# A graph layer's row gathers: one chunk in 32 fetched row by row on the SyncE and ScalarE DMA queues

## The chip, the cores and the metric

The kernel runs on one core of a Trainium2 chip. A core has TensorE for matrix products, VectorE and ScalarE for elementwise work, GpSimd, and SyncE, which here only issues DMAs. Each has its own instruction stream; they meet through semaphores. The metric is the time of one execution on the device, in microseconds (us), lower being better. The kernel before has a median of 539.93 us over three runs (538.55 to 540.23).

## The reference

`x` has 3125 nodes of 256 values. There are 50000 edges, sorted by destination, each with a source, a destination and one of 8 types. Each type has its own 256 x 256 weight. The layer sums the messages of a node's edges, normalises each of the 256 columns over all nodes, adds `x`, and normalises each row.

```
all_h = jnp.einsum('ni,rio->nro', h, weight)
msg = all_h[src, rel]
agg = jax.ops.segment_sum(msg, dst, num_segments=h.shape[0])
mean = jnp.mean(agg, axis=0)
var = jnp.mean(jnp.square(agg - mean), axis=0)
out = (agg - mean) * jax.lax.rsqrt(var + BN_EPS) * gamma + beta
...
x = _layernorm(x + out, axis=-1)
```

## The kernel before

The kernel sums source rows per destination and type first and multiplies by the weights afterwards. The edges are cut into 391 chunks of 128 (`CHUNKS`). For each chunk GpSimd issues one indirect DMA (`gather`, L281 to L284) that brings the 128 source rows, 1 KB each, into one of 16 slots of `rows`. VectorE builds a 0/1 matrix `select` (L529) that says to which of 16 neighbouring nodes and 8 types each edge belongs. TensorE multiplies the two (`sum_chunk`, L739 to L747) into one of four PSUM slots, `sums`, and VectorE adds that to a ring buffer of node sums, `ring` (`add_window`, L535).

Sixteen chunks are a phase and one row of 128 nodes, a tile. There are 23 phases (`PHASES`) in a hardware loop and a remainder of 23 chunks (`REST`) written out. Within a phase TensorE also carries out the weight product of an earlier tile, in 32 steps (`project`, L713) that are spread behind the chunks from the third on. ScalarE copies its result to `agg_t` (L349) and clears the tile's ring part (L393). VectorE folds the margin of the ring at each phase's start (L546, L548), having loaded sixteen column positions into registers (L557).

The index lists come from ScalarE: it converts four columns of `source` to `staged` (L346), a quarter of the sixteen at a time (`PARTS` is 4), and does that for the next phase as soon as the four chunks that used the same slots have been multiplied (`stage_next`, L379 to L382). GpSimd waits for `stage_loaded[h]` and issues four gathers (L299 to L304). So GpSimd may run ahead of TensorE, up to the slots not yet free. The semaphore `multiplied` counts chunks, with 16 added at the start so that the first waits pass.

SyncE loads edges, weights and, once the sixteenth gather has landed, `x` in two pieces (L256 to L259). Until the outputs are ready at the end it has no further work. After the last chunk and projection come the normalisation over nodes, the addition of `x`, the row normalisation and the stores.

Of the kernel before, what the change touches and what calls it, by code (L numbers as in the profile page):

```python
# [25 lines left out]
I32 = mybir.dt.int32  # L26
# [4 lines left out]
P = 128  # L31
NODES, DIM, RELS, EDGES = 3125, 256, 8, 50000
# [39 lines left out]
POOL_NORMS, DVE_NORMS = (12, 16, 17, 19, 21), (23, 24)  # L72
ROW_SLOTS = 4


def build(nc, x, src, dst, rel, weight, gamma, beta, out):
    with ExitStack() as ctx:
        def sb(name, shape, dt=F32):
            return ctx.enter_context(nc.sbuf_tensor(name, shape, dt))

        def sem(name):
            return ctx.enter_context(nc.semaphore(name))
# [16 lines left out]
        place = sb("place", [1, TABLE], I32)  # L99
        staged = sb("staged", [P, PARTS, PART], I32)  # L100
        rows = sb("rows", [P, PHASE, DIM])
        lattice = sb("lattice", [P, RELS, WINDOW])
        lattice_tile = sb("lattice_tile", [P, RELS, P])
        select = sb("select", [P, SEL_SLOTS, RELS, WINDOW])
# [46 lines left out]
        first_staged = sem("first_staged")  # L151
        stage_loaded = [sem(f"stage_loaded{h}") for h in range(PARTS)]
        gathered = [sem(f"gathered{k}") for k in range(PHASE)]
        selected = sem("selected")
        multiplied = sem("multiplied")
        window_added = sem("window_added")
# [72 lines left out]
        def wait_normed(eng, first, end):  # L229

            for done, tiles in ((normed, act_norms), (pool_normed, POOL_NORMS), (dve_normed, DVE_NORMS)):
                if any(first <= t < end for t in tiles):
                    eng.wait_ge(done, sum(t < end for t in tiles))

        block = ctx.enter_context(nc.Block())


        @block.sync
        def _(sp):

            with nc.allow_non_contiguous_dma(reason="512 values"):
                sp.dma_start(staged[:, 0, :], src[0:PART * P].rearrange("(k e) -> e k", e=P)).then_inc(first_staged, 16)
            load_blocks(sp, dst_rows, dst, dst_in)
            load_blocks(sp, rel_rows, rel, rel_in)
            sp.wait_ge(padded, 1)
            load_rest(sp, dst_rows, dst, dst_in)

            sp.dma_start(dst_rows[last_full:REST_CHUNKS, FULL_BLOCKS, LAST_EDGES:P],
                         dst[EDGES - (P - LAST_EDGES):EDGES].rearrange("(a b) -> a b", a=1)).then_inc(dst_in, 16)
            load_rest(sp, rel_rows, rel, rel_in)  # L250
            sp.dma_start(w_sb[:, :, :, :], weight.rearrange("r (h p) o -> p r h o", p=P)).then_inc(weight_in, 16)
            with nc.allow_non_contiguous_dma(reason="256 values each"):
                sp.dma_start(gamma_t[:, :], gamma.rearrange("(h p) -> p h", p=P)).then_inc(affine_in, 16)
                sp.dma_start(beta_t[:, :], beta.rearrange("(h p) -> p h", p=P)).then_inc(affine_in, 16)
            full = (TILES - 1) * P
            sp.wait_ge(gathered[PHASE - 1], 16)  # L256
            sp.wait_ge(padded, 2)
            sp.dma_start(z[:, 0:TILES - 1, :], x[0:full, :].rearrange("(t p) f -> p t f", p=P)).then_inc(x_in, 16)
            sp.dma_start(z[0:LAST_NODES, TILES - 1, :], x[full:NODES, :]).then_inc(x_in, 16)  # L259

            for first, end in SETS:
                rows_end = min(end, TILES - 1)
                wait_normed(sp, first, rows_end)
                sp.dma_start(out[first * P:rows_end * P, :].rearrange("(t p) f -> p t f", p=P),
                             z[:, first:rows_end, :]).then_inc(stored, 16)
            wait_normed(sp, TILES - 1, TILES)
            sp.dma_start(out[full:NODES, :], z[0:LAST_NODES, TILES - 1, :]).then_inc(stored, 16)
            sp.wait_ge(stored, 16 * (len(SETS) + 1))
# [3 lines left out]
        def _(pool):  # L272
# [23 lines left out]
            pool.wait_ge(flag_ready, 1)  # L296
            bad = pool.value_load(violations[0:1, 0:1], min_val=0, max_val=1)
            with pool.If(bad < 1):
                with pool.Fori(1, PHASES) as i:  # L299
                    for h in range(PARTS):  # L300

                        pool.wait_ge(stage_loaded[h], i + 1)
                        pool.sem_inc(part_started, 1)
                        gather_part(h, PART)  # L304
                for n in range(-(-REST // PART)):
                    pool.wait_ge(stage_loaded[n % PARTS], PHASES + 1 + n // PARTS)
                    gather_part(n % PARTS, min(PART, REST - n * PART))
# [24 lines left out]
        def _(act):  # L332
# [15 lines left out]
            def copy_agg(o, column, count, done):  # L348
                act.activation(agg_t[:, o, bass.ds(column, count)], proj[:, o, 0:count], ACT.Copy).then_inc(done, 1)  # L349
# [28 lines left out]
            with act.If(bad < 1):  # L378
                def stage_next(i, h):  # L379

                    act.wait_ge(multiplied, (i + 1) * PHASE + (h + 1) * PART)
                    stage(h, (i + 1) * PHASE + h * PART)  # L382

                with act.Fori(0, PHASES) as i:
                    for h in range(PARTS):
                        stage_next(i, h)
                        if h == 1:
                            act.wait_ge(projected[0], i + 1)
                            copy_agg(0, (i - 1 + PAD_TILES) * P, P, agg_copied[0])

                    act.wait_ge(projected[1], i + 1)
                    copy_agg(1, (i - 1 + PAD_TILES) * P, P, agg_copied[1])
                    act.activation(ring[:, :, :, bass.ds(((i + RING_TILES - 1) & (RING_TILES - 1)) * P, P)],  # L393
                                   zeros[:, None, None, :].to_broadcast([P, HALVES, RELS, P]),
                                   ACT.Copy).then_inc(tile_cleared, 1)
                for n in range(PARTS, -(-REST // PART)):
                    stage_next(PHASES, n % PARTS)
                for i in range(PHASES, TILES + 1):
                    for o in range(HALVES):
                        act.wait_ge(projected[o], i + 1)  # L400
                        copy_agg(o, (i - 1 + PAD_TILES) * P, P, agg_copied[o])
                        if (i, o) == (TILES, 0):
                            batch_norm(0)
# [288 lines left out]
        def _(pe):  # L692
# [43 lines left out]
            pe.wait_ge(flag_ready, 1)  # L736
            bad = pe.value_load(violations[0:1, 0:1], min_val=0, max_val=1)
            with pe.If(bad < 1):
                def sum_chunk(c, k, phase):  # L739
                    pe.wait_ge(gathered[k], (phase + 1) * 16)  # L740
                    pe.wait_ge(selected, c + 1)
                    pe.wait_ge(window_added, c + 1)
                    for h in range(HALVES):
                        last = pe.matmul(sums[:, k % SUM_SLOTS, h * P:(h + 1) * P], rows[:, k, h * P:(h + 1) * P],  # L744
                                         select[:, k % SEL_SLOTS, :, :].rearrange("p r n -> p (r n)"),
                                         start=True, stop=True)
                    last.then_inc(multiplied, 1)  # L747

                pe.wait_ge(tile_cleared, 2)
                pe.wait_ge(ring_cleared, 2)  # L750
                with pe.Fori(0, PHASES) as i:
                    for k in range(PHASE):
                        sum_chunk(i * PHASE + k, k, i)
                        if k == FOLD_LAG:
                            pe.wait_ge(margin_folded, i + 1)
                        project(((i + RING_TILES - 1) & (RING_TILES - 1)) * P, steps_behind(k, FOLD_LAG, PHASE),
                                [(agg_copied[o], i + 1) for o in range(HALVES)], projected)
                start = LAST_AT + FOLD_LAG
                for k in range(REST):
                    c = PHASES * PHASE + k  # L760
                    sum_chunk(c, k % PHASE, PHASES + k // PHASE)
                    if k == FOLD_LAG:
                        pe.wait_ge(window_added, c - FOLD_LAG + SUM_SLOTS)
                    if FOLD_LAG <= k < start:
                        project((TILES - 3) % RING_TILES * P, steps_behind(k, FOLD_LAG, start),
                                [(agg_copied[o], PHASES + 1) for o in range(HALVES)], projected)
                    if k == start:
                        pe.wait_ge(window_added, c - FOLD_LAG + SUM_SLOTS)
                    if k >= start:
                        project((TILES - 2) % RING_TILES * P, steps_behind(k, start, REST),  # L770
                                [(agg_copied[o], PHASES + 2) for o in range(HALVES)], projected)
                pe.wait_ge(margin_folded, PHASES + 1)
                project((TILES - 1) % RING_TILES * P, range(STEPS),
                        [(agg_copied[o], PHASES + 3) for o in range(HALVES)], projected)
# [73 lines left out]
```

## Time and profile before

| | |
|---|---|
| median of three runs | 539.93 us |
| profiled execution: span, first to last instruction | 538.8 us |
| TensorE busy (matmul) | 450.7 us, 84% |
| GpSimd busy | 380.9 us, 71% |
| VectorE busy | 310.5 us, 58% |
| ScalarE busy | 100.3 us, 19% |
| indirect gathers | 391, mean 951 ns |
| DMA traffic | 60.53 MB, mean 112 GB/s |

The profile comes from one execution, whose span is 1.1 us under the median of the runs. An engine is busy while an instruction of its own runs; instructions on registers, semaphores and DMA issues of SyncE and ScalarE are not counted as busy but appear under the names SPq and ACTq, the engines' queues. A gather on GpSimd is counted. "PE" is TensorE, "PEld" its weight loads, "DVE" VectorE, "ACT" ScalarE, "POOL" GpSimd. On TensorE one float32 product appears as two matmul rows, so a chunk's two products are four.

### The profile page before, as it was taken

Reading aid. Unit: us, or ns where it says so; the run is one execution under the profiler, and the core shown is the slowest. Engines: PE = TensorE matmul, PEld = TensorE weight load, DVE = VectorE, ACT = ScalarE, POOL = GpSimd, SP = SyncE. Lnnn points to the kernel's source line nnn. Section 1 sums busy time; section 2 is a strip of 40 time slices with the busy share of each in tenths; the row PEclk is TensorE's granted clock in tenths of the full one; section 3 lists DMA queues with packets and bytes.
Section 4 is the critical chain, followed back from the end, with each engine's and each line's share of the span. In section 5 each row is a group of like instructions: output and inputs, shape, how many; then the busy total and the mean of one; then the engine's idle time right before and its main releaser. Section 6 shows DMA issues by size and latency. Waiting matters only on the chain.

```text
span 538.8 us, 12106 instructions
## 1 busy us (share of the span) xinstructions
PE 450.7 (84%) x3338; PEld 411.7 (76%) x3338; DVE 310.5 (58%) x1009; ACT 100.3 (19%) x210; POOL 380.9 (71%) x410
## 2 busy tenths in 40 slices
PE   2888988988988988988988988988988888999681
PEld 1888977877887877877877887877777777889670
DVE  7566655565555555565565565465465565465484
ACT  6022022022022022022012112111111111100353
POOL 6777777777777777777777777777777777775301
PEclk9999999998989999999998988999999998999997
DMA  8494333333333333333333333333333333333024
GB/s 244 119 298 148 107 100 104 107 106 102 104 107 103 103 106 107 104 102 105 107 104 103 105 107 104 102 106 107 102 103 106 107 103 103 107 108 89 5 70 169
DMA packets 29524, 60.53 MB, mean 112 GB/s; under 512 B 7532, under 2 KB 17000, under 8 KB 29512
## 3 DMA queue, kind: packets, MB, share of 16 engines
q0 software_dynamic: 18768, 51.27, 32.7%
q1 hardware_dynamic: 10330, 8.90, 5.2%
q10 hardware_dynamic: 414, 0.20, 0.1%
q8 instruction: 7, 0.11, 0.1%
q14 instruction: 5, 0.04, 0.0%
HBM read 57.15 MB, written 3.20 MB: 112 GB/s over the span
## 4 chain that ended last, share of the span: by engine, by line
POOL 38%; PE 25%; issue 22%; DVE 7%; DVEq 3%; ACT 1%; DMA 1%; POOLq 0%; ACTq 0%
POOL rows L282 38%; PE sums L744 13%; PE proj L713 11%; DVEq L557 2%; DVE ring L535 1%; DVE ln_stats L647 1%; ACT z L437 1%; DVE ring L546 1%; DMA rows<-in_x,staged 1%; DVE ring L548 1%; DVE select L529 1%; DVE z L642 1%; DVEq L546 0%; PE proj L815 0%; PE proj L732 0%
## 5 line engine op out<-in xcount | busy, mean ns | idle before, releaser
L282 POOL DMA_INDIRECT rows<-in_x,staged x391 | 371.8, 951 | 121.4 <-issue 115.5
L744 PE MATMUL sums<-select,rows 128*128 128x128 f32 x1564 | 267.9, 296 | 62.7 <-DVE select L529 31.6
L744 PEld LDWEIGHTS sums<-select,rows 128*128 128x128 f32 x1564 | 213.6, 198 | 98.0 <-issue 49.5
L535 DVE TENSOR_TENSOR ring<-ring,sums 128x256 f32 x391 | 165.1, 422 | 159.2 <-PE sums L744 155.2
L713 PE MATMUL proj<-ring,w_sb 128*128 (+1 forms) x1664 | 250.5, 282 | 0.7 <-DVE ring L548 0.7
L713 PEld LDWEIGHTS proj<-ring,w_sb 128*128 128x128 f32 x1664 | 221.9, 198 | 0.9 <-DVE ring L548 0.9
L529 DVE TENSOR_SCALAR select<-lattice,key 128x128 f32<-128x128 f32 x391 | 119.9, 307 | 9.2 <-DVE ring L548 5.8
L346 ACT ACTIVATE staged<-source 128x4 int32 (+1 forms) x97 | 19.7, 205 | 345.1 <-PE sums L744 345.0
L393 ACT ACTIVATE ring<-zeros 128x2048 f32 x23 | 43.9, 1910 | 0.0
L546 DVE TENSOR_TENSOR ring<-ring (+1 forms) x24 | 10.3, 427 | 39.4 <-issue 39.4
L349 ACT ACTIVATE agg_t<-proj 128x128 f32 (+1 forms) x52 | 14.4, 277 | 68.6 <-PE proj L713 68.6
L504 DVE BATCH_NORM_STATS2 stats<-agg_t (+2 forms) x56 | 13.4, 280 | 5.1 <-ACT agg_t L349 5.0
L327 POOL TENSOR_SCALAR z<-z,ln_rs,ln_shift 128x256 f32<-128x256 f32 x5 | 2.8, 559 | 16.3 <-DVE ln_shift L665 16.3
L322 POOL TENSOR_SCALAR agg_t<-agg_t,bn_scale,bn_shift 128x640 f32<-128x640 f32 (+1 forms) x6 | 5.3, 898 | 11.2 <-DVE bn_shift L518 11.2
L824 PE MATMUL sums<-ident,agg_t 128*128 128x128 f32 x32 | 5.7, 286 | 4.2 <-DVEq L636 3.0
L824 PEld LDWEIGHTS sums<-ident,agg_t 128*128 128x128 f32 x32 | 4.0, 147 | 4.8 <-issue 3.1
L647 DVE BATCH_NORM_STATS2 ln_stats<-z 128x6 f32<-128x256 f32 x16 | 6.5, 408 | 1.9 <-PE proj L822 1.9
L548 DVE TENSOR_SCALAR ring<-zeros 128x256 f32 (+1 forms) x24 | 7.0, 293 | 0.8
L642 DVE TENSOR_TENSOR z<-z,sums 128x256 f32<-128x256 f32 x16 | 6.5, 406 | 1.0 <-PE sums L824 1.0
L437 ACT ACTIVATE z<-z,ln_shift,ln_rs 128x256 f32<-128x256 f32 x10 | 5.8, 594 | 2.4 <-DVE ln_shift L665 2.4
L696 PE MATMUL turned<-ident,src_f 128*128 128x128 f32 (+1 forms) x4 | 1.1, 387 | 5.8 <-ACT src_f L340 5.8
L696 PEld LDWEIGHTS turned<-ident,src_f 128*128 128x128 f32 (+1 forms) x4 | 0.7, 204 | 6.1 <-issue 6.1
(78 smaller groups left out, 71.2 us busy)
## 6 DMA issues: line engine op xcount, KB each, us to landing
rows<-in_x,staged POOLq DMA_INDIRECT x391, 2.7
z<-in_x SPq DMA_DIRECT2D x1, 3072.0 KB
w_sb<-in_L_gnn_weight SPq DMA_DIRECT2D x1, 2048.0 KB
out<-z SPq DMA_DIRECT2D x3, 640.0 KB
out<-z SPq DMA_DIRECT2D x1, 512.0 KB
out<-z SPq DMA_DIRECT2D x1, 384.0 KB
out<-z SPq DMA_DIRECT2D x1, 256.0 KB
src_rows<-in_src ACTq DMA_DIRECT2D x1, 192.0 KB
```

Of the source, the lines that this page charges most:

```text
L282: pool.indirect_dma_start(out=rows[:, slot, :], out_offset=None, in_=x[:, :], in_offset=bass.IndirectOffsetOnAxis(ap=indices, axis=0)).the ...
L346: act.activation(staged[:, h, :], source[:, bass.ds(column, PART)], ACT.Copy).then_inc(stage_loaded[h], 1)
L349: act.activation(agg_t[:, o, bass.ds(column, count)], proj[:, o, 0:count], ACT.Copy).then_inc(done, 1)
L393: act.activation(ring[:, :, :, bass.ds(((i + RING_TILES - 1) & (RING_TILES - 1)) * P, P)], zeros[:, None, None, :].to_broadcast([P, HALVES ...
L504: return dve.bn_stats(stats[:, o, bass.ds(slot, 1), :], agg_t[:, o, bass.ds(column, count)])
L529: dve.tensor_scalar(select[:, k % SEL_SLOTS, :, :], lattice[:, :, :], key[:, bass.ds(c, 1)], None, ALU.is_equal).then_inc(selected, 1)
L535: dve.tensor_tensor(ring[:, :, :, bass.ds(at, WINDOW)], ring[:, :, :, bass.ds(at, WINDOW)], sums[:, k % SUM_SLOTS, 0:DIM].rearrange("p (h ...
L546: dve.tensor_tensor(to, to, of, ALU.add).then_inc(margin_added, 1)
L548: dve.tensor_scalar(of, zeros[:, None, None, 0:WINDOW].to_broadcast([P, HALVES, RELS, WINDOW]), 0.0, None, ALU.add).then_inc(margin_folded, 1)
L642: dve.tensor_tensor(z[:, t, :], z[:, t, :], row_slot(t), ALU.add).then_inc(z_ready, 1)
L713: last = pe.matmul(proj[:, o, 0:P], w_sb[:, r, h, o * P:(o + 1) * P], ring[:, h, r, bass.ds(at, P)], start=(m == 0), stop=(m == STEPS // 2 ...
L744: last = pe.matmul(sums[:, k % SUM_SLOTS, h * P:(h + 1) * P], rows[:, k, h * P:(h + 1) * P], select[:, k % SEL_SLOTS, :, :].rearrange("p r ...
```

## The change

The 23 phases are treated as eleven pairs and one single. In each pair the last chunk (chunk 31 of 32) is no longer gathered into slot 15 of `rows`. Its 128 rows go to a new buffer `single_rows`, one DMA per row with an address from a register: rows 0 to 95 are issued by SyncE, rows 96 to 127 by ScalarE, eight after each of its four stagings in the first phase of the pair. The sources are loaded from a new tensor `single_src`, 16 (SyncE) or 8 (ScalarE) at a time, into registers. SyncE starts a pair's rows when the last chunk of the pair before has been multiplied. TensorE's loop now holds two phases, and its 32nd chunk waits for `sp_fetched` and `act_fetched`.

```diff
 
+PAIRS = PHASES // 2
+PAIR = 2 * PHASE
+SP_ROWS, ACT_ROWS = 96, 32
+ROW_LOAD = 16
...
+        def fetch_rows(eng, kind, j, first, count, done):
+
+            _, sources = nc.values_load_multi_w_load_instructions(
+                single_src[0:1, bass.ds(j, 1), first:first + count].rearrange("a j e -> a (j e)"), engines=(kind,),
+                min_val=0, max_val=NODES - 1, skip_runtime_bounds_check_because="sources are rows of x")
+            for e in range(count):
+                eng.dma_start(single_rows[first + e:first + e + 1, :], x[bass.ds(sources[e], 1), :]).then_inc(done, 16)
...
+            sp.dma_start(single_src[:, :, :], src[0:PAIRS * PAIR * P].rearrange(
+                "(a j s) -> a j s", a=1, j=PAIRS)[:, :, (PAIR - 1) * P:PAIR * P]).then_inc(single_in, 16)
             full = (TILES - 1) * P
             sp.wait_ge(gathered[PHASE - 1], 16)
             sp.wait_ge(padded, 2)
             sp.dma_start(z[:, 0:TILES - 1, :], x[0:full, :].rearrange("(t p) f -> p t f", p=P)).then_inc(x_in, 16)
             sp.dma_start(z[0:LAST_NODES, TILES - 1, :], x[full:NODES, :]).then_inc(x_in, 16)
+            sp.wait_ge(single_in, 16)
+            sp.wait_ge(flag_ready, 1)
+            bad = sp.value_load(violations[0:1, 0:1], min_val=0, max_val=1)
+            with sp.If(bad < 1):
+                with sp.Fori(0, PAIRS) as j:
+
+                    sp.wait_ge(multiplied, j * PAIR + PHASE)
+                    for first in range(0, SP_ROWS, ROW_LOAD):
+                        fetch_rows(sp, mybir.EngineType.SP, j, first, ROW_LOAD, sp_fetched)
...
-                with pool.Fori(1, PHASES) as i:
+                with pool.Fori(0, PAIRS) as j:
                     for h in range(PARTS):
 
-                        pool.wait_ge(stage_loaded[h], i + 1)
+                        pool.wait_ge(stage_loaded[h], 2 * j + 2)
+                        pool.sem_inc(part_started, 1)
+                        gather_part(h, PART - (h == PARTS - 1))
+                    for h in range(PARTS):
+
+                        pool.wait_ge(stage_loaded[h], 2 * j + 3)
                         pool.sem_inc(part_started, 1)
                         gather_part(h, PART)
...
-                with act.Fori(0, PHASES) as i:
+                def run_phase(i, j=None):
                     for h in range(PARTS):
                         stage_next(i, h)
                         if h == 1:
                             act.wait_ge(projected[0], i + 1)
                             copy_agg(0, (i - 1 + PAD_TILES) * P, P, agg_copied[0])
+                        if j is not None:
+
+                            n = ACT_ROWS // PARTS
+                            fetch_rows(act, mybir.EngineType.Activation, j, SP_ROWS + h * n, n, act_fetched)
 
                     act.wait_ge(projected[1], i + 1)
                     copy_agg(1, (i - 1 + PAD_TILES) * P, P, agg_copied[1])
                     act.activation(ring[:, :, :, bass.ds(((i + RING_TILES - 1) & (RING_TILES - 1)) * P, P)],
                                    zeros[:, None, None, :].to_broadcast([P, HALVES, RELS, P]),
                                    ACT.Copy).then_inc(tile_cleared, 1)
+
+                act.wait_ge(single_in, 16)
+                with act.Fori(0, PAIRS) as j:
+                    run_phase(2 * j, j)
+                    run_phase(2 * j + 1)
+                run_phase(PHASES - 1)
...
-                def sum_chunk(c, k, phase):
-                    pe.wait_ge(gathered[k], (phase + 1) * 16)
+                def sum_chunk(c, k, gathers, pair=None):
+                    if pair is None:
+                        pe.wait_ge(gathered[k], gathers * 16)
+                    else:
+                        pe.wait_ge(sp_fetched, (pair + 1) * (SP_ROWS * 16))
+                        pe.wait_ge(act_fetched, (pair + 1) * (ACT_ROWS * 16))
                     pe.wait_ge(selected, c + 1)
                     pe.wait_ge(window_added, c + 1)
                     for h in range(HALVES):
-                        last = pe.matmul(sums[:, k % SUM_SLOTS, h * P:(h + 1) * P], rows[:, k, h * P:(h + 1) * P],
+                        half = slice(h * P, (h + 1) * P)
+                        last = pe.matmul(sums[:, k % SUM_SLOTS, half],
+                                         rows[:, k, half] if pair is None else single_rows[:, half],
                                          select[:, k % SEL_SLOTS, :, :].rearrange("p r n -> p (r n)"),
                                          start=True, stop=True)
                     last.then_inc(multiplied, 1)
...
-                with pe.Fori(0, PHASES) as i:
+                def run_phase(i, last_slot_gathers, pair=None):
                     for k in range(PHASE):
-                        sum_chunk(i * PHASE + k, k, i)
+                        if k < PHASE - 1:
+                            sum_chunk(i * PHASE + k, k, i + 1)
+                        else:
+                            sum_chunk(i * PHASE + k, k, last_slot_gathers, pair)
                         if k == FOLD_LAG:
                             pe.wait_ge(margin_folded, i + 1)
                         project(((i + RING_TILES - 1) & (RING_TILES - 1)) * P, steps_behind(k, FOLD_LAG, PHASE),
                                 [(agg_copied[o], i + 1) for o in range(HALVES)], projected)
+
+                with pe.Fori(0, PAIRS) as j:
+                    run_phase(2 * j, j + 1)
+                    run_phase(2 * j + 1, None, pair=j)
+                run_phase(PHASES - 1, PAIRS + 1)
                 start = LAST_AT + FOLD_LAG
                 for k in range(REST):
                     c = PHASES * PHASE + k
-                    sum_chunk(c, k % PHASE, PHASES + k // PHASE)
+                    last_slot = k % PHASE == PHASE - 1
+                    sum_chunk(c, k % PHASE, PAIRS + 2 if last_slot else PHASES + 1 + k // PHASE)
```

In each of the pieces below L246 is the register load of the sources, L250 the row's DMA with the register operation ahead of it (ISA).

GpSimd, from the first sixteen gathers to the end of the gathers. Before:

```order
L282 DMA rows<-in_x,staged 128x256 x16
L299 UNCONDITIONAL_BRANCH
L299 ISA
L282 DMA rows<-in_x,staged 128x256 x16
L299 REGISTER_ALU
L299 COMPARE_AND_BRANCH
L282 DMA rows<-in_x,staged 128x256 x23
```

Now:

```order
L327 ISA
L310 DMA rows<-in_x,staged 128x256 x15
L335 REGISTER_ALU
L310 DMA rows<-in_x,staged 128x256 x16
L327 REGISTER_ALU
L327 COMPARE_AND_BRANCH
L310 DMA rows<-in_x,staged 128x256 x23
```

The loop's body went from 16 gathers for one phase to 31 for two, and it runs 11 times in place of 22.

SyncE, from the two loads of `x` to the first rows. Before, the stores followed directly:

```order
L258 DMA z<-in_x 128x24x256
L259 DMA z<-in_x 53x256
L264 DMA out<-z 128x5x256 x3
L264 DMA out<-z 128x4x256
```

Now (`violations` is the flag that chooses between the two paths of the kernel):

```order
L277 DMA z<-in_x 128x24x256
L278 DMA z<-in_x 53x256
L281 TENSOR_LOAD violations
L281 ISA x2
L282 COMPARE_AND_BRANCH
L283 UNCONDITIONAL_BRANCH
L283 ISA
L246 ISA
L246 TENSOR_LOAD single_src
L250 ISA
L250 DMA single_rows<-in_x 1x256
L250 ISA
```

Between the loads and the stores stands a loop of 6 register loads and 96 pairs of a register operation and a DMA.

ScalarE, at the start of its loop. Before:

```order
L384 ISA
L346 ISA
L346 ACTIVATE staged<-source 128x4
L381 REGISTER_ALU
L346 ISA
L346 ACTIVATE staged<-source 128x4
```

Now:

```order
L435 ISA
L379 ISA
L379 ACTIVATE staged<-source 128x4
L246 ISA
L246 TENSOR_LOAD single_src
L250 ISA
L250 DMA single_rows<-in_x 1x256
L250 ISA
```

Behind a staging now stand a load of eight registers and eight rows before the next staging's wait.

## Rows read from the trace of the kernel before

**Rows 1.** The page's chain that ended last, by engine and by line

```profile
POOL 38%; PE 25%; issue 22%; DVE 7%; DVEq 3%; ACT 1%; DMA 1%; POOLq 0%; ACTq 0%
```

**Rows 2.** Timeline of GpSimd (start us, us, ...), then the gather's line

```profile
251.98 0.95 POOL L282 DMA_INDIRECT rows<-in_x,staged  x1 [0.30 <-issue]
253.23 0.95 POOL L282 DMA_INDIRECT rows<-in_x,staged  x1 [0.30 <-issue]
254.48 0.95 POOL L282 DMA_INDIRECT rows<-in_x,staged  x1 [0.30 <-issue]
...
DMA to landing us min/median/max: 2.6/2.7/6.7
```

**Rows 3.** Busy time by stretch, one per phase; columns in its first row

```profile
core 0: us, PE busy (x) PEld busy (x) DVE busy (x) ACT busy (x) POOL busy (x), PEclk, DMA share, GB/s
14.00:33.30 19.30, 18.23 (x130) 17.94 (x131) 11.52 (x37) 1.10 (x5) 14.72 (x16) 1.00 0.50 153
33.30:50.00 16.70, 14.51 (x129) 14.32 (x129) 11.23 (x36) 3.25 (x7) 12.49 (x14) 1.00 0.77 246
50.00:68.30 18.30, 16.24 (x131) 16.05 (x131) 11.55 (x36) 3.25 (x7) 13.98 (x15) 0.91 0.36 104
68.30:88.30 20.00, 17.23 (x130) 15.29 (x129) 11.18 (x36) 3.24 (x7) 15.12 (x17) 1.00 0.35 103
```

**Rows 4.** Timeline of SyncE's queue at the start

```profile
2.31 0.43 SPq L200 DMA_DIRECT2D dst_rows<-in_dst  x1
2.78 0.24 SPq L201 DMA_DIRECT2D dst_rows<-in_dst  x1
3.06 0.25 SPq L248 DMA_DIRECT2D dst_rows<-in_dst  x1
3.35 0.27 SPq L200 DMA_DIRECT2D rel_rows<-in_edge_type  x1
3.66 0.25 SPq L201 DMA_DIRECT2D rel_rows<-in_edge_type  x1
3.95 0.39 SPq L251 DMA_DIRECT2D w_sb<-in_L_gnn_weight  x1
```

**Rows 5.** Timeline of ScalarE at the start, then line 393 (ns min/median/max)

```profile
2.17 0.23 ACTq L201 DMA_DIRECT2D src_rows<-in_src  x1
...
5.05 0.63 ACT L340 ACTIVATE src_f<-src_rows 128x512 f32<-128x512 int32 x1 [1.12 <-DMA src_rows<-in_src]
...
L393 ACTq FUSED_REGOPS  x23: 51/51/51, 33.6 to 469.9; - x23
```

**Rows 6.** Lines 557, 377 and 546: register loads and register operations

```profile
L557 DVEq TENSOR_LOAD <-place x23: 1097/1101/1141, 14.0 to 449.4; - x23
...
L377 ACTq TENSOR_LOAD <-violations x1: 472/472/472, 11.2 to 11.2; - x1
L377 ACTq FUSED_REGOPS  x1: 168/168/168, 11.8 to 11.8; - x1
...
L546 DVEq FUSED_REGOPS  x46: 71/102/153, 15.4 to 450.9; - x46
```

**Rows 7.** Timeline of TensorE, first phase and second phase

```profile
19.02 1.06 PE L744 MATMUL sums<-select,rows 128*128 128x128 f32 x4
...
38.31 0.61 PE L744 MATMUL sums<-select,rows 128*128 128x128 f32 x4
38.76 0.61 PE L713 MATMUL proj<-ring,w_sb 128*128 x4
39.21 0.61 PE L744 MATMUL sums<-select,rows 128*128 128x128 f32 x4
```

**Rows 8.** Timeline of SyncE's queue, the loads of x

```profile
27.77 0.37 SPq L258 DMA_DIRECT2D z<-in_x  x1
28.18 5.09 SPq L259 DMA_DIRECT2D z<-in_x  x1
```

**Rows 9.** The gather's line up to 58.8 us, then GpSimd's timeline there

```profile
L282 POOL DMA_INDIRECT rows<-in_x,staged x43: 942/949/1260, 4.3 to 57.6; - x43
...
58.82 0.95 POOL L282 DMA_INDIRECT rows<-in_x,staged  x1 [0.30 <-issue]
```

**Rows 10.** Timeline of TensorE, the last chunk and the last projection

```profile
497.10 0.66 PE L744 MATMUL sums<-select,rows 128*128 128x128 f32 x4
...
499.15 7.41 PE L713 MATMUL proj<-ring,w_sb 128*128 128x128 f32 x64 [0.73 <-DVE ring L548]
```

More of the change, by code:

```diff
@@ L101, in build @@
         rows = sb("rows", [P, PHASE, DIM])
+        single_src = sb("single_src", [1, PAIRS, P], I32)
+        single_rows = sb("single_rows", [P, DIM])
         lattice = sb("lattice", [P, RELS, WINDOW])
@@ L153, in build @@
         gathered = [sem(f"gathered{k}") for k in range(PHASE)]
+        single_in = sem("single_in")
+        sp_fetched, act_fetched = sem("sp_fetched"), sem("act_fetched")
         selected = sem("selected")
```

## The prediction

> **What bounds the kernel now.** I read the chain of waits first. GpSimd's gather line holds 38% of it and "issue", the small pauses between gathers, 22%; TensorE has 25% [rows 1]. The timeline of a steady stretch shows why: a gather starts every 1.25 us (0.95 busy, 0.30 pause) and none waits for an index list [rows 2]. Sixteen make a phase of 20.05 us. The table of stretches gives TensorE's own pace: the second phase, whose gathers had run ahead, took 16.7 us, the third 18.3, all later ones 20.0 [rows 3]. So from about 68 us on GpSimd's issue rate sets the time, and TensorE has some 3.3 us of slack per phase. The third reading decides the forecast: what SyncE pays for one small DMA [rows 4].
>
> **What the change removes.** Eleven gathers of 391. A pair of phases has 31 gathers, 31 x 1.253 = 38.85 us, in place of 40.1. If nothing else were late this is 11 x 1.253 = 13.8 us.
>
> **What one row costs its issuer.** The program shows for each row one fused register operation and one DMA. DMAs of a single contiguous piece occupied SyncE's queue for 0.24, 0.25 and 0.25 us, with starts 0.28 to 0.31 apart [rows 4]; ScalarE's took 0.23 [rows 5]. That is 0.285 with its gap. No register operation of SyncE is in the trace; ScalarE's takes 51 ns [rows 5], 0.08 with a 0.03 gap. A row is thus 0.365 us and 96 rows are 35.1. Bounds: 0.285 (the register operation costs nothing) to 0.43 (it costs 0.14 with its gap, as the slowest form on VectorE does, [rows 6]). I take 0.365, whose two parts are nearest rows.
>
> Each 16 rows need one load of 16 registers. VectorE's load of 16 took 1.10 us, ScalarE's of one 0.47 [rows 6]. I take 1.10 plus 0.12 for its address and gap, times six: 7.3 us; bounds 3.5 and 7.5. The Trainium skill (Runtime: NRT & Kernel Launch, "Instruction fetch mechanics") puts such a load at about 200 ns a register; by that estimate sixteen are 3.2 us and the total would rise by another 11 x 12.6 = 139 us. VectorE's row speaks against it, so it is not in the sum.
>
> SyncE and ScalarE issue together for 32 of the 128 rows. The six-row load took SyncE 0.43 us while ScalarE's DMA was being issued beside it, and 0.27 alone [rows 4, 5]. If two such issues exclude each other, a row of each needs 2 x 0.24 = 0.48 us in place of 0.365, 3.4 us for 32 rows. Ends are 0 and 7.7 (32 times a full 0.24); I take half of 3.4, 1.7. SyncE's work for one pair is then 35.1 + 7.3 + 1.7 = 44.1 us.
>
> **What the waits make of it.** There is one buffer of fetched rows. SyncE waits at the head of its loop for the multiplication of the pair's last chunk, and TensorE waits at the next such chunk for all 96 rows. So one round is closed: SyncE's 44.1, the landing of the last row, TensorE's multiplication, SyncE again. Landing: a gather lands 2.7 us after its start, 1.75 after its issue [rows 2]; ScalarE's last small load was waited for until 2.65 us after its issue ended [rows 5]. I take 2.1. The multiplication is 0.7 [rows 7], the release 0.1. A round takes 47.0 us, against 38.85 for GpSimd's gathers and 2 x 16.7 for TensorE. The new bound is SyncE, and the gain of 13.8 us buys nothing. Behind TensorE's wait stand its projections, VectorE's additions, and ScalarE's staging of the last four columns; GpSimd cannot start those four gathers and stops too. ScalarE's own share, 8 rows and a load of 8 registers in about 3.8 us per four chunks, comes behind each staging; staging has 12 chunks of lead, so I cost it at nothing. Without that cover it would add up to 3.8 us in each pair. The extra traffic is none: the same bytes move, in 128 rows of 1 KB.
>
> **The first round** starts late. SyncE waits for gather 15, issues the load of x at 27.8, and is held by the second piece until 33.3 [rows 8]. A register load and a branch (0.9 from the same steps on ScalarE, [rows 6]) and 44.1 + 2.9 follow: chunk 31 is done at 81.2 us, where before it was at 50. GpSimd runs out of staged columns after its 43rd gather, at 58.8 [rows 9], and stands for 22 us.
>
> **The sum**, from the span's start: 81.2 + ten rounds of 47.0 = 551.2 at chunk 351. Then 39 chunks remain. GpSimd's last 27 gathers need 34 us, TensorE's pace is slower: one phase of 16.7, plus 2.6 for slow matmuls after its long idle (the first phase took 19.3 and its groups of four 1.06 us in place of 0.61, [rows 3, 7]), plus 23 chunks of 0.45 and 64 projection steps of 0.22, with 0.9 for the fold: 25.5. That is 44.8. From the last chunk to the end the kernel before has 538.8 - 498.0 = 40.8 [rows 10], unchanged. 551.2 + 44.8 + 40.8 = 636.8, and 1.1 between the profiled span and the median of the runs (539.9): **638 us**, 18% slower.
>
> **Rivals.** (a) *SyncE keeps up and nothing changes.* It needs its work at or under 35.9 us (38.85 less 2.9), 0.298 a row. For it: the DMA alone is 0.285. Then the first round still ends near 72.2, GpSimd stands until 72.5, for 13.7 us, and the 13.8 saved are gone: 540. Against it: every register operation in the trace takes time. The Trainium skill leans this way (DMA: Bandwidth & Descriptors, "Issuing engines are not separate DMA queues": issuing costs usually little next to the transfer); here the issue of 96 rows alone is 27 us by the rows.
>
> (b) *Faster.* Small DMAs in a stream cost less than at the kernel's start, 0.20 a row with all. The work is 26.5, chunk 31 is done at 63.6, GpSimd stands for 5.1 and keeps 8.7: 531. It decides from a work of about 33 us, where the first stall falls below 12. Against it: four single DMAs, each behind another kind, all took 0.235 to 0.252.
>
> (c) *Issues on the two queues fully exclude each other*, at 7.7 a pair in place of 1.7: a round of 53, 638 + 11 x 6 = 704. For it: the slow neighbours at the start; against it: the two queues seldom step exactly together.
>
> (d) *One DMA engine takes all rows and each waits for its own completion.* The 53-row load held SyncE for 5.1 us, at most 0.10 a row, behind three megabytes [rows 8]; so a row would have to cost four times this. At 0.5 us a row the round is 60 and the time about 780.
>
> **Chances.** The forecast's mechanism (SyncE's issue sets a round of 40 to 53) 0.74; (a) 0.08; (b) 0.11; (c) 0.05; (d) 0.02. Within the first, 0.33 a row with no contention gives a round of 41.9 and 582; 0.32 with shorter register loads 39.6 and 556; 0.43 a row 53.2 and 706. The range 538 to 695 takes in (a) and leaves out (b), half of (c), (d) and the edges, some 0.18. Differences of 0.3% (1.6 us) are what this kernel's runs can tell. Faster 0.11, same 0.08, slower 0.81. The likeliest case's own range is 575 to 690.
>
> **What would show it.** Right: the start-to-start spacing of row DMAs near 0.365 on SyncE; a wait of about 10 us per pair at one sums matmul, released by the row DMAs; GpSimd idle once a pair behind a staging, 8 us on average; a first stall to about 81; pairs 47 us apart. Wrong: a spacing under 0.30, gathers at 1.25 us without pause after the first stall (then (a) or (b)), or row DMAs that grow past 0.3 us each whenever ScalarE issues (then (c)). The most fragile term is the 0.08 for the register operation and the 0.245 for the DMA, each 0.01 of which moves the time by 11 us.

## The result and the profile after

The changed kernel takes 665.45 us (median of four runs, 662.76 to 671.06) against 539.97 us. The ratio is 1.234, with a 95% interval of 1.231 to 1.238: 23% slower. The forecast was 638 us, slower, with a range of 538 to 695. The profiled execution has a span of 669.2 us. The changed kernel's runs spread over 8 us, those of the kernel before over 1.7.

The page of the changed kernel, first its chain by engine and by line, which answers [rows 1], then two groups of its costliest instructions (line, engine, operation, count | busy us, mean ns | idle time before and what ended most of it):

```profile
SPq 59%; issue 22%; PE 10%; DMA 3%; DVE 2%; POOL 2%; ACT 1%; DVEq 0%; POOLq 0%
SPq L250 46%; SPq L246 12%; PE sums L792 5%; PE proj L756 5%; POOL rows L310 2%; DMA single_rows<-in_x 2%; SPq L278 1%; DVE ln_stats L690 1%; ACT z L480 1%; DMA rows<-in_x,staged 1%; DMA staged<-in_src 0%; DVE z L685 0%; PE proj L880 0%; PE proj L873 0%; DVE ln L696 0%
...
L310 POOL DMA_INDIRECT rows<-in_x,staged x380 | 362.6, 954 | 255.2 <-ACT staged L379 147.4
...
L792 PE MATMUL sums<-select,single_rows 128*128 128x128 f32 x44 | 13.1, 454 | 176.0 <-DMA single_rows<-in_x 176.0
```

GpSimd's gathers fell from 38% of the chain to 2%, and SyncE's queue now holds 59%: the rows' DMAs (L250) and the loads of their sources (L246). TensorE waited 176 us before the eleven fetched chunks. GpSimd, which had stood only 3.3 us in all for staged index lists before, stood 147 us for them.

What SyncE and ScalarE pay for one row and for one load, from lines 250 and 246 (ns min/median/max, then first and last start), is what [rows 4 to 6] had to be stretched to:

```profile
L250 SPq FUSED_REGOPS  x1056: 37/37/43, 35.7 to 581.1; - x176
L250 SPq MOVE single_rows<-in_x x1056: 29/29/37, 35.8 to 581.2; - x176
L250 SPq DMA_DIRECT2D single_rows<-in_x x1056: 224/225/1556, 35.8 to 581.2; - x176
...
L246 SPq TENSOR_LOAD <-single_src x66: 995/1137/1151, 34.7 to 573.8; - x66
L246 ACTq FUSED_REGOPS  x44: 51/51/60, 20.0 to 553.6; - x44
L246 ACTq TENSOR_LOAD <-single_src x44: 578/722/734, 20.1 to 553.7; - x44
```

There are three instructions per row, not two. The chain of waits around the end of one round (start us, us, what) shows all its parts:

```profile
132.65 0.23 SPq L250
133.06 1.26 DMA single_rows<-in_x
134.31 0.33 issue
134.64 1.21 PE sums L792 x4
135.86 0.06 SPq L246
135.96 1.14 SPq L246
137.26 0.27 SPq L250
137.72 0.23 SPq L250
138.12 0.23 SPq L250
```

Row DMAs start 0.41 us apart. The last of round 1 (the rounds are counted from 0) starts at 133.06 and ends its issue at 133.28, the waiting multiplication starts at 134.64, and SyncE's next round at 135.86. Eleven waiting multiplications start between 84.8 and 582.8 us, ten rounds of 49.8 us.

### The profile page after: what moved, and what is told of

Read it like the earlier page. It is cut to its first block, busy times and chain, and to the rows that moved or that the text cites. A ratio compares the mean times of both kernels' runs of the same rounds, so it can differ in the third digit from the quotient of the medians.

```text
span 669.2 us, 16500 instructions
## 1 busy us (share of the span) xinstructions
PE 429.1 (64%) x3338; PEld 415.9 (62%) x3338; DVE 305.8 (46%) x1009; ACT 99.0 (15%) x211; POOL 371.7 (56%) x399
## 4 chain that ended last, share of the span: by engine, by line
SPq 59%; issue 22%; PE 10%; DMA 3%; DVE 2%; POOL 2%; ACT 1%; DVEq 0%; POOLq 0%
SPq L250 46%; SPq L246 12%; PE sums L792 5%; PE proj L756 5%; POOL rows L310 2%; DMA single_rows<-in_x 2%; SPq L278 1%; DVE ln_stats L690 1%; ACT z L480 1%; DMA rows<-in_x,staged 1%; DMA staged<-in_src 0%; DVE z L685 0%; PE proj L880 0%; PE proj L873 0%; DVE ln L696 0%
## 5 line engine op out<-in xcount | busy, mean ns | idle before, releaser
L310 POOL DMA_INDIRECT rows<-in_x,staged x380 | 362.6, 954 | 255.2 <-ACT staged L379 147.4
L792 PE MATMUL sums<-select,rows 128*128 128x128 f32 x1520 | 250.6, 294 | 40.4 <-DVE select L572 37.6
L756 PE MATMUL proj<-ring,w_sb 128*128 (+1 forms) x1664 | 256.8, 287 | 0.7 <-DVE ring L591 0.7
L792 PEld LDWEIGHTS sums<-select,rows 128*128 128x128 f32 x1520 | 216.8, 208 | 47.9 <-DVE select L572 45.5
L756 PEld LDWEIGHTS proj<-ring,w_sb 128*128 128x128 f32 x1664 | 228.4, 204 | 0.9 <-DVE ring L591 0.9
L792 PE MATMUL sums<-select,single_rows 128*128 128x128 f32 x44 | 13.1, 454 | 176.0 <-DMA single_rows<-in_x 176.0
L792 PEld LDWEIGHTS sums<-select,single_rows 128*128 128x128 f32 x44 | 10.2, 322 | 177.8 <-issue 177.8
L572 DVE TENSOR_SCALAR select<-lattice,key 128x128 f32<-128x128 f32 x391 | 116.3, 298 | 9.2 <-DVE ring L591 5.8
L430 ACT ACTIVATE ring<-zeros 128x2048 f32 (+1 forms) x23 | 43.9, 1910 | 0.0
L547 DVE BATCH_NORM_STATS2 stats<-agg_t (+2 forms) x56 | 14.4, 283 | 18.0 <-ACT agg_t L382 16.5
L355 POOL TENSOR_SCALAR agg_t<-agg_t,bn_scale,bn_shift 128x640 f32<-128x640 f32 (+1 forms) x6 | 5.3, 892 | 17.5 <-DVE bn_shift L561 17.5
```

Source lines behind the costliest of these rows:

```text
L310: pool.indirect_dma_start(out=rows[:, slot, :], out_offset=None, in_=x[:, :], in_offset=bass.IndirectOffsetOnAxis(ap=indices, axis=0)).the ...
L547: return dve.bn_stats(stats[:, o, bass.ds(slot, 1), :], agg_t[:, o, bass.ds(column, count)])
L572: dve.tensor_scalar(select[:, k % SEL_SLOTS, :, :], lattice[:, :, :], key[:, bass.ds(c, 1)], None, ALU.is_equal).then_inc(selected, 1)
L756: last = pe.matmul(proj[:, o, 0:P], w_sb[:, r, h, o * P:(o + 1) * P], ring[:, h, r, bass.ds(at, P)], start=(m == 0), stop=(m == STEPS // 2 ...
L792: last = pe.matmul(sums[:, k % SUM_SLOTS, half], rows[:, k, half] if pair is None else single_rows[:, half], select[:, k % SEL_SLOTS, :, : ...
```

## Experiments

All times are medians; ratios are against the kernel before, run on the same chip.

### Is it SyncE's issue, and by what per row?

`e1_64` and `e2_80` shift rows from SyncE to ScalarE, in ScalarE's groups of up to 12:

```diff
-SP_ROWS, ACT_ROWS = 96, 32
+SP_ROWS, ACT_ROWS = 64, 64          # e2_80: 80, 48
+ACT_A, ACT_B = [12, 12, 12, 8], [12, 8, 0, 0]   # e2_80: [12, 12, 12, 12], [0, 0, 0, 0]
...
```

> SyncE fetches 80 rows, ScalarE 48 (12 behind each staging of the first phase). Theory A: the round falls by one block, 49.8 to 41.9 us, and the first one as well: 665.5 - 11 x 7.86 = 579 us. Theory B (the landing of 128 separate rows or the contention of the queues): no change, near 665 us, or slower because ScalarE's rows meet SyncE's more often.

Measured: 591.7 us, ratio 1.092 [1.089, 1.096].

> SyncE fetches 64 rows of each single chunk and ScalarE 64 (12, 12, 12, 8 behind the stagings of the pair's first phase, 12 and 8 behind two of the second). Theory A (SyncE's issue sets the round: 7.86 us per block of 16 rows plus 2.6 us of landing, multiplication and release): a round needs 4 x 7.86 + 2.6 = 34 us, under GpSimd's 38.85, so GpSimd is the bound again; the first stall stays (chunk 31 near 69 us, GpSimd idle some 12 us) and eats most of the 13.8 us saved: about 538 us. Theory B (what costs is any DMA issued row by row, through its DMA engine or through contention of the two queues): the 128 rows cost the same wherever they are issued, time stays above 630 us.

Measured: 568.9 us, ratio 1.053 [1.050, 1.056]. Theory B, a price that follows the rows wherever they are issued, falls: moving a sixth and a third of SyncE's rows took off 74 and 97 us. But theory A's numbers were missed by 13 and 31 us. Rounds in `e1_64` were mostly 41.5 us, not under 39. In its waits (us in total, times, longest) VectorE now stands for ScalarE's copy, and TensorE for VectorE:

```profile
PEld sums L791 <- DVE select L571: 108.1, 41, 5.1
PE sums L791 <- DVE select L571: 92.8, 34, 4.9
DVE stats L546 <- ACT agg_t L383: 64.3, 13, 6.0
...
PE sums L791 <- DMA single_rows<-in_x: 24.4, 9, 15.4
```

After the first round its fetched chunk starts 9 to 10 us after SyncE's last row, but about 1.5 us after ScalarE's: SyncE no longer sets the round. It does not set that of `e2_80` either, where TensorE waits for the rows only once, in the first round, and otherwise for VectorE, in rounds of 42.5 to 45 us (the profiled execution took 599.6 us, above the median):

```profile
PE sums L791 <- DVE select L571: 115.1, 34, 6.7
...
PE sums L791 <- DMA single_rows<-in_x: 21.6, 1, 21.6
```

So these two runs show that SyncE's rows carried the time, and not what one row costs.

`e4_static` leaves the split alone and drops the register work of each row:

```diff
-eng.dma_start(single_rows[first + e:first + e + 1, :], x[bass.ds(sources[e], 1), :])
+eng.dma_start(single_rows[first + e:first + e + 1, :], x[first + e:first + e + 1, :])
```

> The row DMAs take constant addresses (rows 0 to 127 of x), so their register operations and moves are gone; the register loads stay. The sums of the single chunks are then those of other rows. Theory A1 (register work is part of the row's price, 0.14 of its 0.41 us): spacing 0.27, a block 5.6 us, a round 36.3 us, GpSimd bound with a first stall of about 14 us: 540 us. Theory A2 (the sequencer hides register work and the DMA alone is spaced 0.41 us): rounds stay at 49.8 and the time at 665 us.

Measured: 537.1 us, ratio 0.995 [0.993, 0.997]. The same 96 DMAs by the same queue into the same buffer, and 128 us are gone. Its line 250 has no register operations; the DMA itself takes a little longer:

```profile
L250 SPq DMA_DIRECT2D single_rows<-in_x x1056: 220/248/2841, 34.5 to 436.8; - x176
```

Rows start 0.290 us apart in place of 0.408, so theory A2 falls: register work is in the row's price, 0.12 us of it. But the run took away more than was meant. With the sources unused, the register loads are gone as well; no instruction of line 246 is left in its trace. SyncE's work fell from 47.2 to 28.4 us a round, not to the 33.7 that was expected (36.3 less 2.6 for the closing), and most rounds are the 38.8 to 38.9 us of GpSimd's gathers. The 128 us are thus the price of register work and loads together. What the rows' register work alone would do is not shown: with loads of 8.0 us a round put back, an estimate from these figures is 96 x 0.290 + 8.0 + 2.6 = 38.4 us, hardly under GpSimd's 38.85. The landing of many small DMAs, the buffer's closed round and the sharing of the DMA engines are all still there in `e4_static`, so none of these by itself makes the changed kernel slow.

### What the removal alone is worth

`e6_removed` leaves out the eleven gathers and fetches nothing in their place.

```diff
-fetch_rows(sp, ...)        # with its loop and wait; and the same on ScalarE
...
-run_phase(2 * j + 1, None, pair=j)
+run_phase(2 * j + 1, j + 1)
```

> The eleven gathers are gone and nothing is fetched in their place: TensorE multiplies what the slot held from an earlier gather, so the single chunks' sums are those of other rows. This is what the removal alone is worth. Theory A: GpSimd's issue rate is the bound, 11 x 1.253 = 13.8 us: 526 us. Rival (TensorE's or VectorE's own pace takes over first, or the traffic of the gathers did): less, 530 us and above.

Measured: 524.6 us, ratio 0.972 [0.970, 0.974]. The removal is worth 15.3 us, 1.5 more than the 13.8 of eleven issue slots; what the rest is stays open.

### The late first round

`e3_early` fetches round 0 ahead of the load of `x`, `e5_late_x` moves that load behind the loop:

```diff
+                fetch_round(0)
+                load_x()
+                with sp.Fori(1, PAIRS) as j:      # e3_early
...
                 with sp.Fori(0, PAIRS) as j:      # e5_late_x: the loop as it was
                     ...
+            sp.wait_ge(gathered[PHASE - 1], 16)
+            sp.dma_start(z[:, 0:TILES - 1, :], ...)
```

> The split is 96 and 32 as in the changed kernel, but SyncE fetches the first pair's rows before it loads x, not after. Theory A with the late start as a separate one-off term: chunk 31 is multiplied near 61 us in place of 84.8; the load of x then holds the second round back by about 3.4 us; total 665.5 - 20 = 645 us, rounds of 49.8 us as before. If the late start did not matter (GpSimd's stall hidden by its lead), the time stays at 665 us.

Measured: 662.1 us, ratio 1.227 [1.224, 1.230]: 17 us above what was expected. The first waiting multiplication came at 64.1 us, 20.7 earlier as it should, but the next followed after 54.1 us and the others after 51 in place of 49.8. The last came 6.3 us earlier than in the changed kernel; the difference of the medians, 3.4 us, lies within the changed kernel's own spread. Two things held it up. The load of `x` took SyncE 5 us between round 0 and round 1. And with round 0 written out ahead of the loop, every pass now comes with fetches of instructions. Below are the queues of the DMA view between 100 and 550 us (packets, MB, share), of `e3_early`:

```profile
q0 software_dynamic: 13071, 35.69, 27.2%
q1 hardware_dynamic: 1695, 0.87, 0.7%
q14 instruction: 44, 0.36, 0.3%
q10 hardware_dynamic: 568, 0.29, 0.3%
```

The changed kernel has no instruction packet in that stretch. SyncE's chain in `e3_early` has pauses of a third of a microsecond amid the rows, three in a round:

```profile
316.48 0.23 SPq L250
316.70 0.33 issue
317.17 0.22 SPq L250
```

That a taken branch to code outside the engine's small window makes it fetch again is what the Trainium skill says (Runtime: NRT & Kernel Launch, "Instruction fetch mechanics"); in this trace instruction packets come in every pass, 44 against none, and a round is 1 us longer. That the pauses are waits for this code, and that the place of the loop in memory and not its length decides, is my reading, since the packets lie near the pauses and the body is the same; no run shows either.

> The changed kernel's split (96 and 32), with the load of x moved behind SyncE's loop, so that the first round starts as soon as the flag is known and the loop's body stays as it was. Theory A (the first round's late start is a one-off 20.7 us, which the run with the load between the first and the second round lost again to that load and to 1 us per round at SyncE's longer loop): chunk 31 near 64 us, rounds of 49.8 us, 665.5 - 20.7 = 645 us. Theory B (an earlier first round is given back by later ones whatever SyncE's code is): about 662 us again.

Measured: 649.8 us, ratio 1.203 [1.199, 1.207], rounds of 49.8 us again and the first multiplication at 64.4. Theory B (later rounds give an earlier start back) falls. The medians differ by 15.7 us and the two profiled spans by 22; 20.4 were due from the first multiplication's time. The rest lies within the spread of the changed kernel's runs.

### ScalarE's own limit

`e8_order` is `e1_64` with ScalarE's last group of the first phase behind its copy and clearing (the first two lines of the diff are against `e1_64`):

```diff
-                        if j is not None and counts[h]:
+                        if j is not None and counts[h] and h < PARTS - 1:
...
                     act.activation(ring[...], zeros[...], ACT.Copy).then_inc(tile_cleared, 1)
+                    if j is not None and counts[PARTS - 1]:
+                        fetch_rows(act, ..., counts[PARTS - 1], act_fetched)
```

> The 64/64 split of the run at 569 us, with one change: ScalarE's last eight rows of the first phase are issued behind the copy of the second projection half and the clearing, not ahead of them. Theory A3 (VectorE waits at the fifth chunk for that copy, up to 6 us a pair, and TensorE for VectorE): rounds fall from 41.5 to about 39 us, 569 - 10 x 2.5 = 544 us. Theory A4 (ScalarE's 12-row groups of 5.6 us are longer than the 5.0 us between stagings, so its total work and not its order is what is late): rounds stay near 41.5, 569 us.

Measured: 571.6 us, ratio 1.056 [1.052, 1.060], no better. Theory A3 falls and A4 stands, and the timeline of ScalarE in `e8_order` says why (the profiled execution took 577.5 us, above the median; the groups of 12 take as long in `e1_64`):

```profile
246.07 4.82 ACTq L251 DMA_DIRECT2D single_rows<-in_x  x12
251.08 0.20 ACT L380 ACTIVATE staged<-source 128x4 int32 x1 [6.04 <-PE sums L793]
251.20 0.28 ACT L383 ACTIVATE agg_t<-proj 128x128 f32 x1
252.42 4.74 ACTq L251 DMA_DIRECT2D single_rows<-in_x  x12
257.34 0.20 ACT L380 ACTIVATE staged<-source 128x4 int32 x1 [5.86 <-PE sums L793]
258.55 4.72 ACTq L251 DMA_DIRECT2D single_rows<-in_x  x12
263.46 0.20 ACT L380 ACTIVATE staged<-source 128x4 int32 x1 [5.91 <-PE sums L793]
```

A group of 12 takes 6.1 to 6.3 us from one staging to the next, where GpSimd needs 5.0 for four gathers. VectorE's wait for the copy fell from 64.3 to 21.8 us over the run, but chunk 31 starts 1.3 to 1.4 us after ScalarE's last row in each later round: with no slack on its queue, order does not help.

`e7_best`, `e9_56` and `e10_ahead` give SyncE 72 rows in three loads of 24, ScalarE 56, and put the load of `x` behind the loop. They differ in where ScalarE's groups stand (first phase | second phase):

```diff
+SP_ROWS, ACT_ROWS = 72, 56
+ROW_LOAD = 24
+ACT_A, ACT_B = [8, 8, 8, 8], [8, 8, 8, 0]        # e7_best
+ACT_A, ACT_B = [8, 8, 8, 8], [12, 12, 0, 0]      # e9_56
+ACT_A, ACT_B = [8, 8, 8, 8], [8, 8, 0, 0]        # e10_ahead, with 8 more
+                    if ahead:                    # ahead of the first staging
+                        fetch_rows(act, ..., first - ahead, ahead, act_fetched)
```

> A combination: SyncE 72 rows in three loads of 24, ScalarE 56 in groups of 8 (four in the first phase, the last behind copy and clearing, three in the second), the load of x behind SyncE's loop. Theory A: SyncE's round is 72 x 0.408 + 3 x 1.6 + 2.6 = 37 us, ScalarE's groups of 4 us fit between stagings, the first round ends near 53 us and stops nobody: GpSimd is the bound throughout, 539.9 - 13.8 = 526 us. Rival: ScalarE's groups still hold back staging and copies: rounds of 40 to 41 us, 540 to 550 us.

Measured: 553.2 us, ratio 1.025 [1.023, 1.027]. This is nearer the rival, and above even its 550: rounds are 40.0 to 41.8 us, the last one 45.1. Timelines of TensorE and of ScalarE in `e7_best`:

```profile
254.41 0.61 PE L758 MATMUL proj<-ring,w_sb 128*128 x4
259.95 1.20 PE L794 MATMUL sums<-select,single_rows 128*128 128x128 f32 x4 [4.93 <-DMA single_rows<-in_x]
```

```profile
254.00 0.21 ACT L381 ACTIVATE staged<-source 128x4 int32 x1 [4.15 <-PE sums L794]
254.97 3.17 ACTq L251 DMA_DIRECT2D single_rows<-in_x  x8
```

ScalarE's last eight rows cannot start before the third staging of the second phase, which itself waits for chunk 28; they end at 258.1 and TensorE has stood since 255.

> As the combination at 553 us (SyncE 72, ScalarE 56, load of x behind the loop), but ScalarE's second-phase rows are 12 and 12 behind the first and second staging, none behind the third. There ScalarE's last row was issued 1.8 us before the waiting multiplication, SyncE's 4.5 us before. Theory A5 (the group behind the third staging starts only when chunk 28 is done and lasts 5.5 us with its landing, against 3.1 us that TensorE needs to chunk 31): the wait nearly goes, a round is 38.9 to 39.5 us, 528 us. Rival (ScalarE's sum of 56 rows, 7 loads and its own work is what fills the round): 545 us or more.

Measured: 545.0 us, ratio 1.008 [1.007, 1.010]. Better by 8, but rounds are still 39.3 to 42.5 us. The time is the rival's and theory A5's 528 is missed, as groups of 12 are too long for their place, as in `e8_order`: chunk 31 starts 1.5 to 1.8 us after ScalarE's last row in all rounds but the last.

> SyncE 72 rows, ScalarE 56 in seven groups of 8; the first group now stands ahead of the first staging, as the buffer is free by then, so that the last one comes behind chunk 24 and not 28. Theory A5: ScalarE's last row lands before TensorE is at chunk 31, GpSimd is the bound: 526 us, and TensorE does not wait for single_rows. Rival (a closed round through the one buffer costs TensorE its lead each time, whoever fetches): 535 us or more.

Measured: **525.9 us**, ratio 0.973 [0.971, 0.975], faster than both kernels and within 1.4 us of the removal alone. ScalarE has the same 56 rows as in `e9_56` and one load more, so its sum of work, the rival there, was not what filled the round; when its last rows can start was. Rounds go from 37.4 us while GpSimd's lead lasts to 38.9, which is 31 gathers. Its line 797 (waits before it) has TensorE standing for the rows for only 8 us in all, 176 in the changed kernel:

```profile
  DMA rows<-in_x,staged: 12.6, 15
  DMA single_rows<-in_x: 8.2, 4
```

`e12_x_first` is `e10_ahead` with the load of `x` put back ahead of the loop.

> The version at 525.9 us with the load of x put back ahead of SyncE's loop, where the changed kernel has it. Theory A (the late first round is a one-off stall of GpSimd's and, once GpSimd is the bound, is paid in full): chunk 31 near 72 us, GpSimd idle once for some 14 to 15 us after its 43rd gather, 540 to 541 us, which is the whole gain. Rival (GpSimd's later rounds make it good, or the stall is short): 526 to 530 us.

Measured: 543.4 us, ratio 1.007 [1.006, 1.009], 2 to 3 us above theory A's figure. GpSimd's timeline:

```profile
75.46 0.94 POOL L312 DMA_INDIRECT rows<-in_x,staged  x1 [17.27 <-ACT staged L381]
```

One stall of 17.3 us, in place of 14 to 15, and 17.5 us of time: once GpSimd is the bound, the late first round is paid in full, and it is worth more than the whole change brings.

## Why the prediction was right, and where not

**The bound moves to SyncE: right.** GpSimd has its long pause once per pair behind a staging, TensorE its wait at the fetched chunk (longest 34.3 us, the first), rounds have one length, and 128 us vanish when the register work and the register loads are taken away. What was to show it came out larger: TensorE's wait was 14.2 us a round and GpSimd's 11.9, the first round aside, against the "about 10" and "8" of the forecast. GpSimd's timeline around the round shown above:

```profile
128.20 0.95 POOL L310 DMA_INDIRECT rows<-in_x,staged  x1 [0.30 <-issue]
136.96 0.94 POOL L310 DMA_INDIRECT rows<-in_x,staged  x1 [7.81 <-ACT staged L379]
```

**A row at 0.365 us: too cheap, and the main miss.** It was 0.408. The DMA term held (0.225 and a gap of 0.05, against 0.285 in all). The step that failed is "one fused register operation": the order of the instructions shows one, the profile two, an operation of 37 ns and a MOVE of 29, each with a gap, 0.13 in place of 0.08. Ninety-six rows are 39.2 us, not 35.1: +4.1 a round. The upper bound was misread too: VectorE's register operations in [rows 6] take up to 0.153 us before any gap, so 0.14 with its gap is not the slowest of them. The 0.408 lies under either.

**Register loads: nearly right.** A load of 16 took 1.14 us, as VectorE's in [rows 6] said, and six with their surroundings 8.0 us against 7.3. The load of 8 at 0.72 and of 16 at 1.14 make it about 0.05 a register above a base of 0.3, an estimate from these two. By the 200 ns a register of the Trainium skill (Runtime: NRT & Kernel Launch, "Instruction fetch mechanics") it would be an estimated 3.2; the measured 1.14 decides.

**Contention of the two issuing queues, 1.7 us: wrong.** SyncE's DMAs kept 0.224 to 0.225 us, with about 0.3 us of excess in a whole round after the first; the 268 that overlap an issue of ScalarE's have the same median as the 788 that do not. So the 0.43 us of [rows 4] is not what two queues issuing small DMAs cost here; what it is stays open. Rival (c) falls with it.

**The closing of the round, 2.9 us: right in sum, by two misses.** The landing took 1.36 us from the end of the issue, not 2.1. The multiplication and its release took 1.24, not 0.8: after the long wait the four matmuls ran at 421 ns each in place of 275. In `e10_ahead`, where that wait is gone, they take 276 (median). The mean granted clock of these rounds was 0.81 to 0.84 of full speed, against 1.00 in the steady phases of the kernel before; the round behind the first in the changed kernel:

```profile
84.80:134.60 49.80, 33.34 (x256) 32.48 (x256) 22.45 (x72) 6.38 (x14) 29.46 (x31) 0.81 0.29 84
```

So a round was 39.2 + 8.0 + 2.6 = 49.8 us against 47.0: 4.1 + 0.7 - 1.7 - 0.3. Ten of them are 28 of the 32 us by which the span was missed. That it was not more is in part luck: without the contention term, which was not there, the forecast would have been 11 x 1.7 = 19 us lower, 619.

**The first round: right in its course, short in size.** SyncE was held to 33.3 us as in [rows 8], chunk 31 was done at 86.0 in place of 81.2 (the longer round, and one first DMA of 1.56 us behind the load of `x`), and GpSimd ran out after its 43rd gather [rows 9]:

```profile
57.38 0.95 POOL L310 DMA_INDIRECT rows<-in_x,staged  x1 [0.30 <-issue]
87.12 0.94 POOL L310 DMA_INDIRECT rows<-in_x,staged  x1 [28.80 <-ACT staged L379]
```

It stood for 28.8 us, not 22: 4.8 of the difference is the later chunk 31, and another 1.1 us passed from the end of chunk 31 to the gather.

**The rest: right.** 44.8 us were forecast from chunk 351 to the last and 44.6 passed, then 40.8 and 40.6. The step from the span to the median went the other way: 1.1 us was added, and the median lies 3.8 us below the profiled span.

**ScalarE's rows at nothing: true only under the forecast's own bound.** With 32 rows in groups of 8 VectorE waited 16.5 us for its copies over the whole run, against 5.0 before, hidden behind SyncE's round. The forecast's reason spoke of stagings, which have a lead, and left out the copies. Once rows moved to it, ScalarE was the next bound, at a group size one would not guess: 8 rows fit, 12 do not.

**The rivals.** (a), SyncE keeps up and the first stall eats the gain, is what `e4_static` (537 us) and `e12_x_first` (543 us) come near to. For the split of 96 and 32 it wanted SyncE's work at 35.9 us or less, where it was 47.2. The Trainium skill's sentence that issuing usually costs little next to the transfer (DMA: Bandwidth & Descriptors, "Issuing engines are not separate DMA queues"), which leaned to (a), did not decide. For one row the trace agrees: its DMA held the queue for 0.225 us and its chunk started 1.36 us later. But 96 rows in one stream hold the queue for 39.2. (b) needed cheaper rows, 0.20 us with all, which the 0.225 of the DMA alone excludes. (d) falls with the 1.36 us, and with rows that start 0.41 us apart.

## What to carry to other kernels

When work moves to an idle queue, add up its whole instruction stream per item (the moves that an order leaves out too), times the number of items, and hold it against the round of the engine it relieves; under that round the price was next to nothing (525.9 us in `e10_ahead` against 524.6 with nothing fetched), over it every item is paid each time. A buffer used once per round closes a loop through issuer, landing and consumer: each part of that loop counts, and so does the last place at which any issuer may start. Ask as well when the first round can start: here, once GpSimd was the bound, a single late start cost 17.5 us, more than the 14 that the change brings.

## What was not expected of the hardware

- SyncE's and ScalarE's small DMAs did not slow each other: a median of 0.225 us on SyncE with ScalarE issuing beside it or not; on ScalarE 0.224 in the changed kernel and 0.232 in `e1_64`.
- A DMA with a constant address took 0.248 us on SyncE, one with an address from a register 0.225, with its register work apart. Why is open.
- In `e3_early` the same loop body, one round of code further on, cost 1 us more per pass (51 against 49.8), with instruction packets on queue 14 in each.
